# Recommender tower: gathered chunks turned by VectorE instead of TensorE, from one table array

## The edit

The gathers take all cold rows from one array, `tables`, by `ids` plus a first row for each field; VectorE adds it once (`row_of`). The 128 partitions of a gather now hold 32 samples of each of the four fields, so that a chunk is turned by one VectorE transpose of 32x32 blocks from `rows` straight into `et`; TensorE's four transposes, the identity matrix and ScalarE's copy go. The number of gathers (16 a chunk) stays. The places of the turns and of the top-layer steps among the cold groups move, and the first turn stands before the last hot groups. The row numbers for the comparison travel with the first part of the hot tables, the loads at the start go to other queues in another order, and VectorE's first split stands ahead of its first comparison.

```diff
-TURN_AT = {0: 4, 8: 5, 13: 6, 20: 7, 28: 8, 37: 9}
-HID1_FROM = ((1, 2, 3, 4, 5, 6, 7), (9, 9, 10, 10, 11, 11, 12), (14, 14, 15, 16, 17, 18, 19),
-             (21, 22, 23, 24, 25, 26, 27))
-HID2_FROM = ((29, 30, 31, 32), (33, 34, 35, 36))
-OUT_FROM = (38, 39)
+TURN_AT = {0: 4, 8: 5, 14: 6, 20: 7, 29: 8, 37: 9, 46: CHUNKS}
+HID1_FROM = ((1, 2, 3, 4, 5, 6, 7), (9, 10, 11, 12, 14, 15, 16), (17, 18, 19, 21, 22, 23, 24),
+             (26, 27, 28, 29, 30, 31, 33))
+HID2_FROM = ((34, 35, 36, 37), (39, 40, 41, 42))
+OUT_FROM = (44, 45)
...
-            load_ids16(0, 0)
-            sp.dma_start(raw[:, blocks_of(1)].rearrange("p k s d -> p (k s d)"),
-                         x["hot"][:, BLOCKS_BEFORE[1] * P:BLOCKS_BEFORE[2] * P]).then_inc(raw_loaded[1], 16)
+            middle = ROW_NUMBERS + FIRST[0].stop * P
+            sp.dma_start(numbers_raw[:, 0:middle], x["hot"][:, 0:middle]).then_inc(first_loaded[0], 16)
+            last = ROW_NUMBERS + FIRST[1].stop * P
+            sp.dma_start(numbers_raw[:, middle:last], x["hot"][:, middle:last]).then_inc(first_loaded[1], 16)
+            load_raw(1)
             load_ids16(0, 1)
...
-            for n in range(TILES):
-                pool.wait_ge(ids_loaded[n], 16)
                 for c in range(HOT, CHUNKS):
+                    if n == 0:
+                        pool.wait_ge(rows_known, c - HOT + 1)
                     q = turns_to(n, c) - 1
                     if q >= ROW_SLOTS:
-                        before = q - ROW_SLOTS
-                        pool.wait_ge(aux_filled, FILLS["turn", before // COLD, HOT + before % COLD])
-                    for s in range(PER):
-                        field = FIELD[PER * c + s]
-                        for b in range(BT):
-                            nc.gpsimd.indirect_dma_start(
-                                rows[:, q % ROW_SLOTS, b, s * DIM:(s + 1) * DIM], None, x[f"tbl_{field}"],
-                                bass.IndirectOffsetOnAxis(ap=ids_all[:, n * BT + b, field:field + 1], axis=0),
-                            ).then_inc(gathered[q % ROW_SLOTS], 16)
+                        pool.wait_ge(turned, q - ROW_SLOTS + 1)
+                    for j in range(GATHERS):
+                        at = n * GATHERS + j
+                        nc.gpsimd.indirect_dma_start(
+                            rows[:, q % ROW_SLOTS, j, :], None, x["tables"],
+                            bass.IndirectOffsetOnAxis(ap=row_of[:, c - HOT, at:at + 1], axis=0),
+                        ).then_inc(gathered[q % ROW_SLOTS], 16)
...
-            for half in range(2):
-                act.dma_start(raw[:, FIRST[half]].rearrange("p k s d -> p (k s d)"),
-                              x["hot"][:, FIRST[half].start * P:FIRST[half].stop * P]).then_inc(first_loaded[half], 16)
-            act.dma_start(row_number[:, :], x["rows"]).then_inc(numbers_loaded, 16)
+            act.dma_start(ids[:, :, :], x["cold_ids"]).then_inc(ids_loaded, 16)
+            act.dma_start(base[:, :], x["base"]).then_inc(ids_loaded, 16)
+            load_hot_ids(act, 0, 0)
...
-                elif kind == "turn":
-                    act.wait_ge(aux_filled, FILLS[kind, n, c])
-                    if n >= 2:
-
-                        act.wait_ge(prod_made, PAIRS_BEFORE[groups_before(n - 1)])
-                    nc.scalar.activation(et(n, c), aux_ps[:, :], ACT.Copy).then_inc(aux_taken, 1)
...
-            dve.wait_ge(numbers_loaded, 16)
+            def turn(n, c):
+                q = turns_to(n, c) - 1
+                dve.wait_ge(gathered[q % ROW_SLOTS], 16 * GATHERS * (q // ROW_SLOTS + 1))
+                nc.vector.transpose(et(n, c), rows[:, q % ROW_SLOTS].rearrange("p j d -> p (j d)")).then_inc(turned, 1)
+
+            dve.wait_ge(ids_loaded, 32)
+            for c in range(COLD):
+                nc.vector.tensor_scalar(row_of[:, c, :], ids[:, c, :], base[:, c:c + 1], None,
+                                        ALU.add).then_inc(rows_known, 1)
+            dve.wait_ge(first_loaded[0], 16)
+            split_rest(FIRST[0], 0)
             compare(0)
-            split_rest(FIRST[0], 0)
-            compare(1)
             split_lo(FIRST[0], 0)
             split_rest(FIRST[1], 1)
+            compare(1)
+            split_lo(FIRST[1], 1)
             compare(2)
-            split_lo(FIRST[1], 1)
...
-            def turn(n, c):
-                q = turns_to(n, c) - 1
-                if q == 0:
-                    pe.wait_ge(ident_loaded, 16)
-                pe.wait_ge(aux_taken, JOB["turn", n, c])
-                pe.wait_ge(gathered[q % ROW_SLOTS], GATHERS * (q // ROW_SLOTS + 1))
-                for b in range(BT):
-                    last = nc.tensor.transpose(aux_ps[:, b * P:(b + 1) * P], rows[:, q % ROW_SLOTS, b, :],
-                                               ident[:, :])
-                last.then_inc(aux_filled, 1)
```

More of the change, by code:

```diff
@@ L18 @@
 TILES = BATCH // TB
-BT = TB // P
 PER = P // DIM
 CHUNKS = FIELDS // PER
+GATHERS = TB // DIM
 HOT = 3
@@ L26 @@
 FIELD = HOT_FIELDS + tuple(f for f in range(FIELDS) if f not in HOT_FIELDS)
-VOCAB = {f: 1250 if f == 4 else 1000 for f in HOT_FIELDS}
+ROWS = (12500, 1000, 12500, 12500, 1250, 1250, 12500, 1250, 12500, 1000, 12500, 125000, 125000, 125000, 1000, 1250,
+        1250, 1250, 1250, 1000, 125000, 125000, 12500, 125000, 1000, 12500, 1000, 1250, 12500, 1000, 12500, 1000,
+        1000, 12500, 12500, 1000, 1250, 12500, 1250, 1000)
 COLD = CHUNKS - HOT
 def row_blocks(c, s):
-    return -(-VOCAB[FIELD[PER * c + s]] // P)
+    return -(-ROWS[FIELD[PER * c + s]] // P)
 ROW_BLOCKS = [max(row_blocks(c, s) for s in range(PER)) for c in range(HOT)]
@@ L92 @@
 ROW_SLOTS = 6
+ROW_NUMBERS = 16
 def pair(i, j):
@@ L115, in work @@
             open_groups += [(n, of) for of in HOT_GROUPS if of[0] == c]
-    for x, of in enumerate(open_groups):
-        if x == 1:
-            plan.append(("turn", 0, HOT, 0))
+    plan.append(("turn", 0, HOT, 0))
+    for of in open_groups:
         group(*of)
@@ L140, in steps_of @@
     for k, c in TURN_AT.items():
-        steps[k].append(("turn", n, c, 0))
-    if n + 1 < TILES:
-        steps[45].append(("turn", n + 1, HOT, 0))
+        if c < CHUNKS:
+            steps[k].append(("turn", n, c, 0))
+        elif n + 1 < TILES:
+            steps[k].append(("turn", n + 1, HOT, 0))
     if n > 0:
@@ L160, in ends_job @@
 def ends_job(kind, n, c, k):
-    return (kind == "turn" or (kind == "hot" and k == ROW_BLOCKS[c] - 1)
+    return ((kind == "hot" and k == ROW_BLOCKS[c] - 1)
             or (kind == "hid1" and k == Z_BLOCKS - 1)
@@ L199, in constants @@
         pick_dense[d, d // PER, PER * DENSE_SLOT + d % PER] = 1.0
-    rows = (np.arange(P)[:, None] + P * np.arange(max(ROW_BLOCKS))[None, :]).astype(np.float32)
-    return {"ident": np.eye(P, dtype=np.float32), "pick": pick, "pick_dense": pick_dense, "rows": rows}
+    first = np.cumsum([0] + [ROWS[f] for f in FIELD[HOT * PER:]])[:-1].reshape(COLD, PER)
+    base = np.repeat(first.T, DIM, axis=0).astype(np.float32)
+    return {"pick": pick, "pick_dense": pick_dense, "base": base}
 def lay_out(inputs):
@@ L207, in lay_out @@
     hot = np.zeros((P, BLOCKS_BEFORE[HOT], PER, DIM), np.float32)
+    cold_ids = ids[:, list(FIELD[HOT * PER:])].reshape(TILES, GATHERS, DIM, COLD, PER).transpose(4, 2, 3, 0, 1)
     for c in range(HOT):
@@ L228, in lay_out @@
     dense[:DENSE] = np.asarray(inputs["dense_ctx"]).T
-    out = {"ids": ids, "hot_ids": np.ascontiguousarray(ids[:, list(HOT_FIELDS)].T.astype(np.int16)),
+    out = {"cold_ids": np.ascontiguousarray(cold_ids).reshape(P, COLD, -1), "hot_ids": np.ascontiguousarray(ids[:, list(HOT_FIELDS)].T.astype(np.int16)),
            "hot": hot.reshape(P, -1), "pairs": w, "dense": dense, "w1": w1,
@@ L234, in lay_out @@
            "b2": np.ascontiguousarray(np.asarray(inputs["b_top2"]).reshape(-1, P).T)}
-    out |= {f"tbl_{f}": np.ascontiguousarray(inputs[f"tbl_{f}"]) for f in FIELD[HOT * PER:]}
+    out["hot"] = np.concatenate([np.zeros((P, ROW_NUMBERS), np.float32), out["hot"]], axis=1)
+    out["hot"][:, :max(ROW_BLOCKS)] = np.arange(P)[:, None] + P * np.arange(max(ROW_BLOCKS))[None, :]
+    out["tables"] = np.concatenate([np.asarray(inputs[f"tbl_{f}"]) for f in FIELD[HOT * PER:]])
     return out
 def dlrm_tower_kernel(nc, x, out):
-    ids_v = x["ids"].rearrange("(t p) f -> p t f", p=P)
     out_v = out.rearrange("(t b) o -> t o b", b=TB)
@@ L259, in dlrm_tower_kernel @@
         pick_dense = sb("pick_dense_sb", [DIM, PER, P // PER])
-        ident = sb("ident_sb", [P, P])
         z_hot = sb("z_hot", [P, TILES, TB])
-        rows = sb("rows", [P, ROW_SLOTS, BT, P])
+        rows = sb("rows", [P, ROW_SLOTS, GATHERS, DIM])
         dense = sb("dense", [DIM, BATCH])
-        ids_all = sb("ids_all", [P, TILES * BT, FIELDS], INT32)
-        row_number = sb("row_number", [P, max(ROW_BLOCKS)])
+        ids = sb("ids", [P, COLD, TILES * GATHERS], INT32)
+        base = sb("base", [P, COLD])
```

(75 more changed lines are left out.)

## The computation

```python
e = jnp.stack([tbl_0[ids[:, 0]], ..., tbl_39[ids[:, 39]]], axis=1)   # 2048 x 40 x 32, f32
vi, vj = e[:, I, :], e[:, J, :]                                      # all 780 pairs of fields
z = jnp.einsum('bke,kef,bkf->bk', vi, W, vj)                         # W: 780 x 32 x 32
h = jnp.concatenate([z, dense_ctx], axis=1)                          # 780 + 16
h = jnp.maximum(h @ W_top1 + b_top1, 0.0)                            # 512
h = jnp.maximum(h @ W_top2 + b_top2, 0.0)                            # 256
y = h @ W_top3                                                       # 1
```

## The kernel as it stood

| | |
|---|---|
| median of 3 runs | 716.49 us |
| the profiled execution | 715.75 us, span 714.0 us |
| TensorE matmul busy | 684.6 us (96%) |
| VectorE busy | 567.1 us (79%) |
| ScalarE busy | 67.3 us (9%) |
| GpSimd busy | 433.9 us (61%) |
| chain of waits that ended last | PE 90%, DVE 7%, DMA 1%, ACT 1% |

### One profiled run, no edit

The page is one execution under the profiler, slowest core; times in us unless marked ns, Lnnn a source line. Parts: engine busy times, 40 slices in busy tenths (PEclk is TensorE's granted clock), DMA queues, the critical chain, the costliest instruction groups (busy, mean ns, idle before and its releaser), DMA issues.

```text
span 714.0 us, 12793 instructions
## 1 busy us (share of the span) xinstructions
PE 684.6 (96%) x5632; PEld 200.6 (28%) x5632; DVE 567.1 (79%) x552; ACT 67.3 (9%) x105; POOL 433.9 (61%) x456
## 2 busy tenths in 40 slices
PE   2699999999999999999999999999999999999998
PEld 0233333322232222222222222222222222222243
DVE  3889997999999886778888877788898777888900
ACT  2201011010000001101010011010100101101011
POOL 5777777777777777777777777777777720000000
PEclk9999999999999999999999999999999999999999
DMA  8953004110000000000001100010000000000000
GB/s 236 307 125 74 14 14 145 16 15 14 14 14 14 14 15 15 14 14 14 15 14 14 15 15 14 14 14 14 14 15 14 14 6 1 2 1 1 1 0 0
DMA packets 24047, 22.96 MB, mean 32 GB/s; under 512 B 8308, under 2 KB 22228, under 8 KB 23832
## 3 DMA queue, kind: packets, MB, share of 16 engines
q0 software_dynamic: 14528, 7.70, 7.2%
q1 hardware_dynamic: 9032, 13.92, 6.7%
q10 hardware_dynamic: 432, 0.53, 0.3%
HBM read 22.11 MB, written 0.01 MB: 31 GB/s over the span
## 4 chain that ended last, share of the span: by engine, by line
PE 90%; DVE 7%; DMA 1%; ACT 1%; issue 1%; DVEq 0%; ACTq 0%
PE t_ps L575 33%; PE z_ps L597 28%; PE aux_ps L618 10%; PE aux_ps L555 8%; PE t_ps L630 3%; DVE prod L515 3%; PE aux_ps L625 3%; PE aux_ps L610 2%; DVE onehot L500 2%; DMA row_number<-const_rows 1%; PE t_ps L634 1%; PE aux_ps L638 1%; DVE prod L518 1%; DVE prod L519 1%; PE z_ps L592 1%
## 5 line engine op out<-in xcount | busy, mean ns | idle before, releaser
L404 POOL DMA_INDIRECT rows<-in_tbl,ids_all x448 | 430.4, 961 | 142.0 <-issue 135.9
L515 DVE TENSOR_TENSOR prod<-t_ps,et_odd 128x1024 f32<-128x1024 f32 x182 | 213.8, 1219 | 50.2 <-PE t_ps L575 49.8
L515 DVE TENSOR_TENSOR prod<-t_ps,et_even 128x1024 f32<-128x1024 f32 x182 | 212.4, 1218 | 30.3 <-PE t_ps L575 29.1
L597 PE MATMUL z_ps<-prod,pick_sb 128*32 128x512 f32 x1680 | 225.9, 605 | 1.8 <-DVE prod L519 1.4
L575 PE MATMUL t_ps<-et_hot,w 32*128 32x512 f32 x840 | 130.7, 640 | 2.7 <-ACT et_even L452 1.4
L555 PE MATMUL aux_ps<-onehot,piece 128*32 128x512 bf16 x1176 | 75.3, 398 | 22.6 <-DVE piece L490 13.8
L597 PEld LDWEIGHTS z_ps<-prod,pick_sb 128*32 128x32 f32 x1680 | 33.4, 108 | 167.8 <-DVE prod L515 133.6
L500 DVE TENSOR_SCALAR onehot<-ids,row_number 128x2048 bf16<-128x2048 int16 (+1 forms) x104 | 68.1, 719 | 12.5 <-DMA row_number<-const_rows 10.9
L618 PE MATMUL aux_ps<-z,w 128*32 128x512 f32 x576 | 73.9, 592 | 0.0
L575 PE MATMUL t_ps<-et_even,w 32*128 32x512 f32 x420 | 69.7, 640 | 0.0
L575 PE MATMUL t_ps<-et_odd,w 32*128 32x512 f32 x420 | 66.9, 640 | 0.0
(11 more groups left out here) (38 smaller groups left out, 156.8 us busy)
## 6 DMA issues: line engine op xcount, KB each, us to landing
rows<-in_tbl,ids_all POOLq DMA_INDIRECT x448, 2.4
ids<-in_hot_ids SPq DMA_DIRECT2D x12, 512.0 KB, 11.2
w<-in_w SPq DMA_DIRECT2D x1, 1792.0 KB, 7.7
raw<-in_hot SPq DMA_DIRECT2D x1, 640.0 KB, 12.7
w<-in_pairs SPq DMA_DIRECT2D x1, 640.0 KB
w<-in_pairs SPq DMA_DIRECT2D x1, 576.0 KB, 11.2
raw<-in_hot ACTq DMA_DIRECT2D x2, 256.0 KB, 5.2
raw<-in_hot SPq DMA_DIRECT2D x1, 512.0 KB, 8.4
```

What stands on the lines that cost most here:

```text
L404: nc.gpsimd.indirect_dma_start(rows[:, q % ROW_SLOTS, b, s * DIM:(s + 1) * DIM], None, x[f"tbl_{field}"], bass.IndirectOffsetOnAxis(ap=ids ...
L515: last = nc.vector.tensor_tensor(to, ps[:, :, :], et(n, two[0]).unsqueeze(1).to_broadcast([P, 2, TB]), ALU.mult)
L597: last = nc.tensor.matmul(z_ps[col * DIM:(col + 1) * DIM, :], pick[:, slot, :], prod[:, g % PROD_SLOTS, u, :], start=(block_ > 0 and g == ...
```

## On the chip

New time over old: 1.0126, so slower.

The changed kernel takes 724.67 us (median of 4 runs, 724.17 to 728.08), against 716.31 us before in the same measurements: a ratio of 1.0126 (95% interval 1.0093 to 1.0158). It is slower by 1.3%. The profiled execution took 724.33 us with a span of 722.5 us.

A forecast was written before the change was run, and what follows sets the result against it. Behind the lookups TensorE and VectorE run in lockstep, TensorE limiting tiles 1 to 3 and VectorE tile 0. From 716.5 us, less 12 (turns), 1 (spreading), 0 (tile 0) and 1.5 (start), came 702; predicted 702.5 us, range 696 to 710.

The forecast's parts named there:

- The step of the prediction that failed: Tiles 1 to 3: new transposes stand next to top-layer steps, so should fit VectorE's idle time; 12 us gained.
- off the path: ScalarE's copy out of PSUM, which the change removes: said not to bound the time, so no gain was counted.
- the gain from TensorE's turns: Tiles 1 to 3: 21 turns leave TensorE at 0.58 us each, 12 us gained.
- over 3 us: Tiles 1 to 3: TensorE's time for a group with a top-layer step, against 2.35 us for a pair of products.
- Tile 0: 7 x 0.65 us of VectorE idle time go and 7 x 0.7 us of transposes come: about 0.
- The start: First lookup: numbers in the first load and one comparison fewer ahead, 2 us, partly taken back; 1.5 us in the sum.
- Spreading the doubled steps: Tiles 1 to 3: spreading the doubled hid1 steps adds perhaps 1 us of gain.
- the strongest way to the other side: VectorE's transpose takes about 2.8 us, holds TensorE up, loses the 12 us gain; time near 735 us; slower given 0.08.

The follow-up runs named there:

- the best variant: Changed kernel with turns placed earlier, top layers in half steps (whole where two halves share group and weights) and hot ids first in their queue: 694.78 us, 0.9696.

## Afterwards

### Why the prediction was wrong

The prediction was 702.5 us, faster than before, in 696 to 710; the kernel took 724.67 us, slower by 1.3%.

**The main cause: two of the seven turns of each tile come too late.** A turn, now a VectorE transpose, makes a chunk ready for its groups. VectorE works in order, and in the change the turns of chunks 6 and 7 stand behind the products of group 14 and of group 20, while groups 15 and 21, the next ones, are the first to use those chunks. TensorE cannot transform group 15 until VectorE has done 2.35 us of products and then a 0.70 us transpose. The changed kernel shows 13.1 us of such waits in eight, up to 2.2 us each. Three of them were followed by a stretch at the lower level of TensorE's clock, which cost about 1.6 us in the one tile that can be compared with a tile with the same waits and no such stretch (146.24 us against 144.59). With these two turns moved ahead by one and two groups, and nothing else changed, the kernel took 708.91 us, 15.8 us less and 1.1% faster than before. With each turn issued in front of its group's products, at the change's own places, it took 707.80 us. With the turn of chunk 6 alone put back behind group 14 it took 714.39 us, 5.5 us more, which leaves some 10 us for chunk 7.

**The step of the prediction that failed** is the sentence that the transposes stand next to top-layer steps and so fit into VectorE's idle time. It asked whether VectorE had time for a turn, and not whether the turn was done before its chunk was wanted. Nor do most of them stand so: of the seven turns of a tile in the diff, three share their group with a top-layer step (behind groups 14, 29 and 37). For chunk 6 the diff told it: the turn went from behind group 13 to behind group 14, with the chunk's first group at 15. For chunk 7 the place behind group 20 is the old one. There the turn on TensorE cost 0.7 us a tile of waiting for ScalarE's copy, which the prediction called off the path; on VectorE the products of the group stand in front of it, and TensorE waits 2.0 to 2.2 us.

**A second term was mis-sized: the gain from TensorE's turns.** The prediction took 21 x 0.58 us = 12 us for tiles 1 to 3. With the turns on VectorE, the top layers in their old places and no turn late, these tiles gained 3.5 us together. This is the main reason why the kernel with the two turns moved ahead, at 708.91 us, still stayed 6 us above the forecast. With three quarters of each turn left out of the kernel before, 0.32 us of work a turn and 6.4 us in these tiles, they gained 2.2 us. The reason is that a group without a top-layer step needs 2.07 us of TensorE and 2.36 us of VectorE's products. The three slots of `t_ps` tie the engines together, and so TensorE waits in the next transform for about as long as the turn had taken: two groups took 5.58 us with the turn between them and 5.53 us without. The prediction read TensorE's 50.00 busy us of 50 as work on the path; such a wait lies inside a group of matmuls and counts as busy. Its "over 3 us" for a group with a top-layer step was a little high as well: 2.93 in the trace. The Trainium skill, "Trainium Kernel Development and Optimization", section "Performance Expectations", says that matmul busy time is a bad measure of how close a kernel is to roofline (the time that its arithmetic alone would need), because matmuls are pipelined. The traces here agree that it misleads: the best variant shows 49.91 of 50 us in the same stretch and does the tile in 137.65 us instead of 143.93.

**Tile 0** was forecast at about 0, and without the late turns it was 0.8 us faster. There the turns were on TensorE's path: with three quarters of each left out, tile 0 gained 2.3 us, as much as left TensorE. **The start** was forecast to gain 1.5 us. The first stage, up to the last hot group, ended 0.5 us earlier in the changed kernel and 0.8 to 1.7 us earlier in the six other kernels with the same start, since the comparison now waits for the hot ids, put third in their queue. With those ids first it ended 2.4 us earlier in one kernel and 1.2 us in another. **Spreading the doubled steps** (those of `hid1` that stood two to a group) was put at 1 us and measured at 1.2 us.

**What held:** a transpose takes 0.70 us, as estimated from a product of that shape, so the strongest way to the other side, a transpose of 2.8 us, was not what happened. Its own terms (1 us in 21 turns, 2.1 us in seven, the gain of 12 us lost) would have given about 750 us, not 735. VectorE's load did matter, less than its sum: with each transpose done twice, 19.6 us more, the kernel took 12.4 us longer.

Not settled: how much of the 3.5 us in tiles 1 to 3 is the turn itself and how much the 0.7 us a tile in which TensorE waited for ScalarE's copy; and what decides behind which waits the clock falls.

### What to carry to other kernels

When work moves to another engine that runs in order, look up in the program the first use of its result, and count what stands ahead of it in the new engine's queue; a free slot on average is not enough. Where two engines run in lockstep over a few buffers, work taken off the busier one gains only what the other does not need at that very place: read two neighbouring groups from start to start instead of busy shares, which count waits inside a group of matmuls. Then fill the groups that have nothing beside them: spreading the top layers in half steps, with the turns placed early and the hot ids first in their queue, took this kernel to 694.78 us, where moving the turns to VectorE, with the top layers in their old places, gave 710.09. Whether half steps would have gained as much in the kernel before was not tried.

### What the runs showed of the hardware

A 32x32-block transpose of 128x512 f32 on VectorE took 0.70 us, about as long as a product of 128x512 f32 from PSUM (0.68 us in the same trace). TensorE's granted clock fell to its lower level (1.2 of 2.4 GHz) behind three of the five waits of 1.8 to 2.2 us, and behind none of the three of 0.96 us; the sums of one group took 1.89 us there instead of 1.07. Two half steps of 256 samples, each with weight loads of its own, took as long as one of 512 (0.98 and 0.97 us to the next transform).
